# A message-passing layer with a gated FFN: the edge loop's message kept in PSUM, its block numbers packed for TensorE, and GpSimd's power moved in front of the gathers

### Which function is being tuned?

```python
hi, hj = h[ei], h[ej]                      # 103125 edges, 3125 nodes, 256 features
x = jnp.concatenate((hi, hj, d2), axis=-1)
msg = jax.nn.silu(x @ mW1 + mb1)
msg = _layer_norm(msg, ln_g, ln_b)
msg = jax.nn.silu(msg @ mW2 + mb2)
agg = jax.ops.segment_sum(msg, ei, num_segments=h.shape[0])
y = jnp.concatenate((h, agg), axis=-1)
y = jax.nn.silu(y @ uW1 + ub1) @ uW2 + ub2
return h + y
```

### What was edited?

The second Silu now writes its result back into PSUM, in place, and the high part is taken from there directly afterwards, ahead of the norm. VectorE subtracts the high part from the message in PSUM, in the middle of its slot instead of at the end. The second matmul, which reuses that PSUM buffer two pairs later, waits for the low part instead of for the Silu. TensorE loads one word of six packed block numbers per iteration and unpacks one number per slot with two register operations; VectorE prepares a second packed list, shifted by two pairs. GpSimd's power comes in front of the gathers of its slot.

```diff
--- before.py
+++ after.py
@@ -40,6 +40,7 @@
 WRING = 12
 PRING = 4
 LAST = 18
+FIRST = 2
 PEEL = 3
 H = 1024
 HC = H // P
@@ -109,8 +110,7 @@
         idx_all = rec_flat[:, TILES:3 * TILES].bitcast(I32)
         rec_rest = rec_flat[:, 3 * TILES:8 * TILES].bitcast(F32)
         node_col = alloc(edge_mem, "node_col", [P, 1], F32)
-        pair_block = alloc(edge_mem, "pair_block", [1, 6 * SIXES], I32)
-        six_blocks = alloc(edge_mem, "six_blocks", [1, SIXES], I32)
+        six_blocks = alloc(edge_mem, "six_blocks", [1, 2, SIXES], I32)
 
 
 
@@ -159,6 +159,7 @@
             tb_c = sb("tb_c", [P, PG, BLOCKS], F32)
             tb_f = sb("tb_f", [P, PG], F32)
             tb_i = sb("tb_i", [P, PG], I32)
+            pair_block = sb("pair_block", [1, FIRST + 6 * SIXES], I32)
             or_ = sb("or_", [P, 2, DCOLS, P], BF16)
             off = sb("off", [P, ACOLS, P], BF16)
             ora = sb("ora", [P, ARING, ACOLS, P], BF16)
@@ -294,7 +295,7 @@
                 sp.wait_ge(s_tb, 1)
                 sp.dma_start(pair_block_d.rearrange("g p -> p g"), tb_i[:, :], allow_slow_non_contiguous=True).then_inc(s_tbd, 16)
                 sp.wait_ge(s_tbd, 16)
-                sp.dma_start(pair_block[:, :], pair_block_d.rearrange("(a g) p -> a (g p)", a=1)[:, 0:6 * SIXES]).then_inc(s_tbl, 16)
+                sp.dma_start(pair_block[:, FIRST:], pair_block_d.rearrange("(a g) p -> a (g p)", a=1)[:, 0:6 * SIXES]).then_inc(s_tbl, 16)
                 sp.wait_ge(s_scat, 16 * SUPERS)
                 for g in range(0, TG, 2):
                     m, n = min(2, TG - g), min(P, TILES - g * P)
@@ -860,11 +861,13 @@
                         for k in range(2):
                             V.tensor_tensor(w2g[:, k, :], w2g[:, k, :], psC[:, D:2 * D], ALU.subtract).then_inc(s_centred, 1)
                 dve.wait_ge(s_tbl, 16)
-                sixes = pair_block[0:1, 0:6 * SIXES].rearrange("a (m i) -> a m i", i=6)
-                link(V.tensor_copy(six_blocks[0:1, :], sixes[:, :, 5]))
-                for i in reversed(range(5)):
-                    link(V.scalar_tensor_tensor(out=six_blocks[0:1, :], in0=six_blocks[0:1, :], scalar=5,
-                                                in1=sixes[:, :, i], op0=ALU.logical_shift_left, op1=ALU.bitwise_or))
+                link(V.memset(pair_block[0:1, 0:FIRST], 0))
+                for k, begin in enumerate((FIRST, 0)):
+                    sixes = pair_block[0:1, begin:begin + 6 * SIXES].rearrange("a (m i) -> a m i", i=6)
+                    link(V.tensor_copy(six_blocks[0:1, k, :], sixes[:, :, 5]))
+                    for i in reversed(range(5)):
+                        link(V.scalar_tensor_tensor(out=six_blocks[0:1, k, :], in0=six_blocks[0:1, k, :], scalar=5,
+                                                    in1=sixes[:, :, i], op0=ALU.logical_shift_left, op1=ALU.bitwise_or))
 
                 for g in range(TG):
                     n = min(P, TILES - g * P)
@@ -891,7 +894,6 @@
             act1 = sb("act1", [P, RING, 2, D], F32)
             normed = sb("normed", [P, 2, 2, D], F32)
             nT = sb("nT", [P, 2, 2, 2, P], F32)
-            msg = rec_rest[:, 0:6 * D].rearrange("p (k n d) -> p k n d", k=3, n=2)
             high = sb("high", [P, 3, 2, D], F32R)
             low = sb("low", [P, 3, 2, D], F32R)
             spare = rec_rest[:, 6 * D + P + 12:6 * D + P + 12 + 132]
@@ -989,6 +991,8 @@
                     pool.tensor_tensor(rstd_e[:, par, :], var_e[:, par, :], exph[:, 0:6], ALU.pow).then_inc(s_root, 1)
 
                 def slot(t, d, j):
+                    if j % 3 == 0 and has(t, 9):
+                        root(d, j)
                     if has(t, 0):
                         need(pool, s_act1, t - RING + 1)
                         if not isinstance(d, int) and j % 3 == 0:
@@ -1000,8 +1004,6 @@
                             pool.indirect_dma_start(
                                 g_rows[:, j, n, :], None, b_table[:, :],
                                 bass.IndirectOffsetOnAxis(ap=which, axis=0)).then_inc(s_gather[j], 16)
-                    if j % 3 == 0 and has(t, 9):
-                        root(d, j)
 
                 def body(d):
                     for j in range(RING):
@@ -1020,8 +1022,10 @@
                 def slot(t, d, j):
                     if has(t, 15):
                         act.wait_ge(s_second, t - 14)
+                        nc.scalar.activation(ps2[:, (j - 15) % 2, :, :], ps2[:, (j - 15) % 2, :, :], ACT.Silu).then_inc(s_msg, 1)
+                        act.wait_ge(s_msg, t - 14)
                         need(act, s_sum, t - 17)
-                        nc.scalar.activation(msg[:, (j - 15) % 3, :, :], ps2[:, (j - 15) % 2, :, :], ACT.Silu).then_inc(s_msg, 1)
+                        nc.scalar.activation(high[:, (j - 15) % 3, :, :], ps2[:, (j - 15) % 2, :, :], ACT.Copy).then_inc(s_high, 1)
                     if has(t, 10):
                         g = (j - 10) // 3
                         act.wait_ge(s_rstd, 2 * d + g + 1)
@@ -1032,9 +1036,6 @@
                                                        ACT.Identity, scale=rstd_e[:, g % 2, k:k + 1],
                                                        bias=shift[:, g % 2, k:k + 1])
                         ins.then_inc(s_norm, 1)
-                    if has(t, 15):
-                        act.wait_ge(s_msg, t - 14)
-                        nc.scalar.activation(high[:, (j - 15) % 3, :, :], msg[:, (j - 15) % 3, :, :], ACT.Copy).then_inc(s_high, 1)
                     if has(t, 12):
                         act.wait_ge(s_nx, t - 11)
                         need(act, s_second, t - 13)
@@ -1071,16 +1072,13 @@
 
             @block.tensor
             def _(pe):
-                regs = [pe.alloc_register(f"pe_block{n}") for n in range(RING)]
+                packed = pe.alloc_register("pe_six")
+                block = pe.alloc_register("pe_block")
 
                 def prepare(d):
 
-                    lo = d * RING - 2
-                    n0, n1 = 0, RING
-                    if isinstance(lo, int):
-                        n0, n1 = max(-lo, 0), min(n1, PAIRS - lo)
-                    if n1 > n0:
-                        pe.reg_load(regs[n0:n1], pair_block[0:1, bass.ds(lo + n0, n1 - n0)])
+                    if not isinstance(d, int) or d < SIXES:
+                        pe.reg_load([packed], six_blocks[0:1, 1, bass.ds(d, 1)])
 
                 def slot(t, d, j):
                     if has(t, 2):
@@ -1089,7 +1087,9 @@
                             pe.wait_ge(s_ew_in[k // 3], 16 * (d + 1 if j >= 2 else d))
                         pe.wait_ge(s_ohT, t - 1)
                         need(pe, s_hid, t - 3)
-                        b = pe.snap(regs[j], min_val=0, max_val=BLOCKS - 1)
+                        pe.reg_alu(block, packed, 5 * j, ALU.logical_shift_right)
+                        pe.reg_alu(block, block, 31, ALU.bitwise_and)
+                        b = pe.snap(block, min_val=0, max_val=BLOCKS - 1)
                         for n in range(2):
                             for part in range(2):
                                 rows = a_sb[:, bass.ds(b, 1), part, :].rearrange("p a n -> p (a n)")
@@ -1118,7 +1118,7 @@
                         mm.then_inc(s_nx, 1)
                     if has(t, 13):
                         pe.wait_ge(s_nT, t - 12)
-                        need(pe, s_msg, t - 14)
+                        need(pe, s_low, t - 14)
                         for n in range(2):
                             for q in range(2):
                                 mm = pe.matmul(ps2[:, (j - 13) % 2, n, :], nT[:, (j - 13) % 2, n, q, :], w2g[:, q, :],
@@ -1144,7 +1144,7 @@
                 def prepare(d):
 
                     if not isinstance(d, int) or d >= LAST // 6:
-                        dve.reg_load([packed], six_blocks[0:1, bass.ds(d - LAST // 6, 1)])
+                        dve.reg_load([packed], six_blocks[0:1, 0, bass.ds(d - LAST // 6, 1)])
 
                 def add(t, j):
                     dve.reg_alu(block, packed, 5 * j, ALU.logical_shift_right)
@@ -1208,6 +1208,10 @@
                         V.tensor_tensor(ohf[:, (j - 15) % 3, :, :], nodes.unsqueeze(1).broadcast_to([P, 2, NB]),
                                         loc_e[:, bass.ds(2 * t - 30, 2)].unsqueeze(2).broadcast_to([P, 2, NB]),
                                         ALU.is_equal).then_inc(s_ohf, 1)
+                    if has(t, 15):
+                        dve.wait_ge(s_high, t - 14)
+                        k = (j - 15) % 3
+                        V.tensor_tensor(low[:, k, :, :], ps2[:, (j - 15) % 2, :, :], high[:, k, :, :], ALU.subtract).then_inc(s_low, 1)
                     variance(t, d, j, 5)
                     shifts(t, d, j)
                     if has(t, 2):
@@ -1223,10 +1227,6 @@
                             ins = V.bn_stats(stat[:, q // 3, 2 * (q % 3) + n, :, :].rearrange("p h w -> p (h w)"),
                                              act1[:, q, n, :])
```

(4 more changed lines are left out.)

### Where does the old version spend its time?

The page is one execution under the profiler, slowest core; times in us unless marked ns, Lnnn a source line. Parts: engine busy times, 40 slices in busy tenths (PEclk is TensorE's granted clock), DMA queues, the critical chain, the costliest instruction groups (busy, mean ns, idle before and its releaser), DMA issues. The chain is left out here.

```text
span 2190.4 us, 47339 instructions
## 1 busy us (share of the span) xinstructions
PE 1876.9 (86%) x11549; PEld 1600.2 (73%) x11550; DVE 1806.0 (82%) x4660; ACT 1591.6 (73%) x3326; POOL 1371.4 (63%) x1293
## 2 busy tenths in 40 slices
PE   3556752699999999999999999999999999999996
PEld 2435542688888888888888888888888888877775
DVE  5999994688888888888888888888888888755895
ACT  2547862688888888888888888888888888733321
POOL 5467776677777777777777777777777777103000
PEclk8987975799999999999999999999999999999998
DMA  3001103443333333333333333333333335201001
GB/s 129 1 6 31 33 26 119 122 138 97 93 93 94 92 95 96 89 95 92 94 99 93 91 96 94 97 90 94 93 93 101 93 91 91 51 1 15 16 1 59
DMA packets 109682, 169.22 MB, mean 77 GB/s; under 512 B 42642, under 2 KB 79428, under 8 KB 109374
## 3 DMA queue, kind: packets, MB, share of 16 engines
q0 software_dynamic: 43168, 114.55, 20.4%
q1 hardware_dynamic: 61504, 48.91, 7.3%
q10 hardware_dynamic: 4954, 5.08, 0.8%
HBM read 156.30 MB, written 11.74 MB: 77 GB/s over the span
## 5 line engine op out<-in xcount | busy, mean ns | idle before, releaser
L1000 POOL DMA_INDIRECT g_rows<-b_table,idx_ring x816 | 878.0, 1076 | 373.6 <-issue 230.4
L1124 PE MATMUL ps<-w2g,nT 128*128 128x256 f32 x3432 | 830.1, 385 | 43.2 <-ACT rec L1024 40.5
L1124 PEld LDWEIGHTS ps<-w2g,nT 128*128 128x128 f32 x3432 | 623.1, 192 | 136.4 <-issue 39.6
L1031 ACT ACTIVATE normed<-act,rec 128x255 f32<-128x255 f32 x858 | 467.6, 599 | 72.0 <-PE psM L1116 39.2
L1217 DVE TENSOR_TENSOR g_rows<-psH,g_rows 128x512 f32<-128x512 f32 x429 | 293.2, 683 | 186.9 <-PE psH L1096 147.0
L1096 PE MATMUL psH<-a_sb,ohT 128*128 x1716 | 343.0, 323 | 36.2 <-DVE ohT L1203 20.1
L1223 DVE BATCH_NORM_STATS2 rec<-act 128x6 f32<-128x256 f32 x858 | 318.8, 413 | 39.9 <-ACT act L1045 37.2
L1096 PEld LDWEIGHTS psH<-a_sb,ohT 128*128 128x128 f32 x1716 | 255.2, 193 | 100.1 <-issue 76.2
L1041 ACT ACTIVATE nT<-psM 128x512 f32<-128x512 f32 x429 | 253.8, 592 | 96.1 <-PE ps L1124 69.7
L1229 DVE TENSOR_TENSOR low<-rec,high 128x512 fp32r<-128x512 f32 x429 | 288.8, 673 | 7.1 <-ACT high L1037 7.1
L1024 ACT ACTIVATE rec<-ps 128x512 f32<-128x512 f32 x429 | 255.9, 597 | 48.8 <-PE psG L1107 26.9
(11 more groups left out here) (202 smaller groups left out, 2328.0 us busy)
## 6 DMA issues: line engine op xcount, KB each, us to landing
loc_rows<-loc_d SPq DMA_DIRECT2D x143, 187.5 KB
g_rows<-b_table,idx_ring POOLq DMA_INDIRECT x816
h_sb<-in_x SPq DMA_DIRECT2D x1, 3125.0 KB
b_table<-b_out SPq DMA_DIRECT2D x25, 125.0 KB
x_all<-in_x ACTq DMA_DIRECT2D x1, 3125.0 KB
out<-x_all SPq DMA_DIRECT2D x5, 625.0 KB
ohT<-ew_d SPq DMA_DIRECT2D x143, 9.0 KB
idx_ring<-rec SPq DMA_DIRECT2D x136, 3.0 KB
```

The lines of the kernel that those rows point to most:

```text
L1000: pool.indirect_dma_start(g_rows[:, j, n, :], None, b_table[:, :], bass.IndirectOffsetOnAxis(ap=which, axis=0)).then_inc(s_gather[j], 16)
L1031: ins = nc.scalar.activation(normed[:, (j - 10) % 2, n, 0:D - 1], act1[:, (j - 10) % RING, n, 0:D - 1], ACT.Identity, scale=rstd_e[:, g % ...
L1124: mm = pe.matmul(ps2[:, (j - 13) % 2, n, :], nT[:, (j - 13) % 2, n, q, :], w2g[:, q, :], start=(q == 0), stop=(q == 1))
```

### How fast was the old version?

| | |
|---|---|
| median of 3 runs | 2187.44 us (2184.53 to 2188.42) |
| the profiled execution | 2192.19 us, span 2190.4 us |
| busy share of the span | TensorE 86%, VectorE 82%, ScalarE 73%, GpSimd 63% |
| mean granted TensorE clock over the span | 0.952 |

### What did the forecast say?

The prediction took ScalarE as the pacing engine between its stalls. ScalarE's order +25 us, the single register load -7 and GpSimd's power 0 summed to +18 us: 2205 us, slower by 0.8%, range 2140 to 2255 us.

### What happened to the run time?

The edit cost 3.5% of the run time.

The changed kernel takes 2266.22 us (median of 9 runs, 2257.49 to 2267.14) against 2188.71 us for the kernel before, measured beside it (10 runs). The ratio is 1.0347 with a 95% interval of 1.0329 to 1.0365: slower by 3.5%, some 78 us.

What follows compares the result with a forecast made beforehand.

Steps and rivals of the forecast that it cites:

- the loss of TensorE's lead over VectorE: At the second matmul, now waiting for VectorE's low part instead of Silu: TensorE loses its lead; no size given.
- ScalarE as the pacing engine, +25 us: On ScalarE, the high part waiting for its own Silu costs 43 to 60 us; half counted, about +25 us.
- The low part fills VectorE's idle time: On VectorE, the mid-slot low part, 0.67 us, is mostly covered by 58.1 us per 500 idle before the hidden add.
- One packed word of block numbers, -7 us: On TensorE, the single register load saves at most 15.4 us per 500 of issue gaps; -7 us counted for the loop.
- GpSimd's power in front of the gathers, 0: On GpSimd, the moved power has slack, so it changes the time by 0.
- The direction: Whole kernel: slower by 0.8%; chance of slower 0.53, within 0.2% 0.10, faster by over 0.2% 0.37.

### Why was the prediction wrong?

**The main cause.** The change makes the second matmul on TensorE wait for the message's low part on VectorE, because the message now stays in the PSUM buffer that this matmul reuses two pairs later. That wait is enough for the loss. With the message in SBUF and everything else as changed, the kernel took 2144.36 us when the second matmul waited for the Silu and 2246.13 us when it waited for the low part; the two differ in one line, and by 101.8 us. Without that wait the change was a gain: 2144.36 us against 2179.68 us for the kernel before, measured beside it.

**How the wait becomes time.** TensorE used to run ahead: the first matmul's end lay 3.34 us, about one slot, before the hidden add that uses it (VectorE's sum of the gathered rows and this result), in the median. With the change it is 0.64 us: VectorE makes the low part in the middle of its own slot, so TensorE can no longer be a slot ahead of it. That lead was of use. TensorE's semaphore updates come late in this loop, measured from the modelled ends of its matmuls: by 1.35 us on average and by more than 0.5 us in 54% of the recorded ones before the change, while VectorE's and ScalarE's come 0.01 us late on average. The lead hid part of that. Without it a late update stops VectorE, VectorE's low part comes late, and TensorE stops as well. With half of the gathers left out the updates come on time (0.01 and 0.02 us), and then the same one-line wait costs 6.0 us instead of 101.8, although the lead is even shorter (0.26 us).

**The step that failed.** The prediction named the loss of TensorE's lead over VectorE and put no term for it into the sum, without a reason. It should have been the largest term: about +102 us by the one-line pair. Nothing in the prediction allows for a semaphore update that comes well after its instruction. The trace before held the warning: VectorE was idle for 58.1 us per 500 before the hidden add, 48.3 of them put down to the first matmul, while the first matmul that the stalled add needed had ended 3.6 us earlier in the median.

**ScalarE as the pacing engine, +25 us.** The prediction took ScalarE to set the pace, estimated that the high part would start 0.62 to 0.66 us after its own Silu, where the next instruction used to start after 0.48, and let the idle time before the norm swallow half of the cost. The delay was sized nearly right (median 0.70 us) and charged wrongly: the order costs nothing that shows. With the message in SBUF, the high part 0.61 us behind its Silu, the low part in mid-slot and the wait on the Silu, the kernel was 1.6% faster than before (ratio 0.9841), no slower than with the old order and the other two parts of the change (0.9865). ScalarE had room for it, being busy for 430.81 of 500 us before; that its waits for TensorE's late updates made that room is likely, but no run shows it by itself. Nor was the norm's idle time filled: it grew from 19.0 to 28.8 us per 500.

**The low part fills VectorE's idle time.** The prediction put the low part, moved to mid-slot, into the idle time before the hidden add. That idle time did fall, from 58.1 to 25.5 us per 500. But it was a wait for late updates, and before the block add (VectorE's sum into the node blocks) 35.2 us appeared where there were 0.3: some 21 us of waiting, and 14.0 us for which the profile shows no wait.

**One packed word of block numbers, -7 us, and GpSimd's power in front of the gathers, 0.** Undersized together. Alone, the two make the kernel faster, ratio 0.9865, 29 us. The register load on TensorE's sequencer shrinks from 1.15 us to 0.30 us per iteration. Which of the two gives how much was not tried.

**The direction** was right (slower), but by luck: the one term that made the forecast slower, ScalarE's 25 us, is not where time was lost. The time was not right: 2205 us forecast with 2255 as the upper bound, 2266 measured. Put together, the message part alone gives a ratio of 1.0567 and the other two parts 0.9865; their product, 1.042, lies some 17 us above the 1.0347 of the whole, so the parts do not simply multiply. The message in PSUM as such is a small matter: 1.0347 with it and 1.0310 with the message in SBUF and the same wait, some 8 us, and the intervals overlap.

One more thing goes with the stalls. Between 450 and 1750 us TensorE's clock was granted at its lower level (1.2 GHz) for 51 us after the change and 10 us before it. With the message in SBUF it was 34 us with the wait for the low part and 10 us with the wait for the Silu; with half of the gathers, where TensorE hardly ever idles, it was never lowered in that stretch. It is part of the loss, but a small one: of the additional 41 us at most half, some 20 us, can be lost work, as the lower level is half of the upper.

### What carries over to other kernels?

Before a wait is moved from an early event to a later one, measure how far the waiting engine runs ahead of its consumer, pair by pair, and what that lead absorbs; engines whose busy shares leave room do not show it. An idle time that the profile puts down to an instruction long finished can come from a late semaphore update, as here; the recorded times of the updates tell, and such a wait is not simply reordered away. If a buffer would have to be held longer, a copy that frees it at the old event keeps the lead: here the message in SBUF, with the other parts of the change, gave 2144.36 us against 2179.68 us for the kernel before. A further PSUM buffer might do the same; it was not tried.

### What did the runs show of the hardware?

In this loop TensorE's semaphore updates come microseconds after the modelled ends while those of VectorE and ScalarE do not. With all gathers they were 1.35 us late on average and up to 5.9 us before the change (0.01 us on average on the other two engines), and some came in bursts: in one place of the changed kernel the updates of four stages, whose modelled ends spread over 2.7 us, arrived within 0.22 us. With the message in SBUF and the wait for the Silu, leaving out half of the gathers (64 instead of 97 GB/s) took TensorE's lateness from 0.78 us to 0.01 us, and its busy time rose from 473.72 to 500 of 500 us. Whether the traffic itself or GpSimd's work on the gathers makes the updates late was not separated: both were cut together. Nor do the traces tell whether the matmuls' results were late or only the word of them, as the ends are modelled; TensorE did go on: between 1206.72 us, the modelled end of a block matmul in the changed kernel, and 1209.70 us, its announcement, it started the matmuls of four more stages.

The Trainium skill, Perfetto Trace Analysis, "Tensor Engine Instruction (MATMUL, LD_WEIGHTS)", says that the profiler estimates a matmul's end and that the semaphore update is pushed only once PSUM has acknowledged all bytes. This trace agrees that the two are different events: in the changed kernel the block matmul with the modelled end 1206.72 us was announced at 1209.70 us. That it was PSUM's acknowledgement that took this long is not shown by any run here.
